# A fused retention-attention and gated-FFN block: POOL held off the first normalisation, separate bank waits, other orders of the splits, last output in 384 and 128 columns

## The edit

POOL waits for all four xn of sequence 0 before it splits the FFN weights. DVE makes xT_lo(0) before `has_lo`, which is now a maximum over three columns, and PE counts with one matmul between the queries and the keys. Chunk 1 of gate waits for q alone, and of up for k. ACT rounds chunk 2 of h before the next sequence's query sigmoid, in all sequences. In the last sequence the split of chunk 1 goes from DVE to POOL. The last output is made and stored in 384 and 128 columns, and ACT stores the second part.

```diff
+        OUT_PARTS = [slice(0, T - P), slice(T - P, T)]
+        def store_last(engine, i):
+            engine.wait_ge(y_ready, B + i)
+            engine.dma_start(out[B - 1][:, OUT_PARTS[i]],
+                             y_out[(B - 1) % 2][:, OUT_PARTS[i]]).then_inc(y_stored[(B - 1) % 2], 16)
...
-            for i, cols in enumerate(HALVES):
-                sp.wait_ge(y_ready, B + i)
-                sp.dma_start(out[B - 1][:, cols], y_out[last][:, cols]).then_inc(y_stored[last], 16)
+            store_last(sp, 0)
...
             rsqrt_var(0)                                   # POOL
+            pool.wait_ge(xn_ready[0], NB)
             for m in range(3):
                 low_ffn(m)
...
                 low_h(b, 0)
+                low_h(b, 1)
                 if b < B - 1:
-                    low_h(b, 1)
                     low_h(b, 2)
...
                 round_h(b, 1)                              # ACT
                 copy_kv(b)
+                round_h(b, 2)
                 if b + 1 < B:
                     sigmoid_q(b + 1)
-                round_h(b, 2)
-                if b + 1 < B:
                     sigmoid_k(b + 1)
+            store_last(act, 1)
...
+            subtract_xT(0)                                 # DVE
             dve.wait_ge(beyond_total_ready, 1)
-            nc.vector.tensor_copy(has_lo[:], ps_a[0:1, 0:1]).then_inc(has_lo_ready, 1)
-            subtract_xT(0)
+            nc.vector.tensor_reduce(has_lo[:], ps_a[0:1, 0:3], mybir.AxisListType.X, ALU.max).then_inc(has_lo_ready, 1)
...
                 if b + 1 < B:
                     subtract_xT(b + 1)
-                else:
-                    low_h(b, 1)
                 gated(b, 2)
...
-            for i, cols in enumerate(HALVES):
+            for i, cols in enumerate(OUT_PARTS):
                 residual(B - 1, out_bank[i], cols, B + i)
...
+            def count_beyond():                            # PE
+                pe.wait_ge(consts_ready, 1)
+                pe.wait_ge(n_beyond_ready, 1)
+                nc.tensor.matmul(ps_a[0:1, 0:3], ones[:], n_beyond[:], start=True, stop=True).then_inc(beyond_total_ready, 1)
...
                     nc.tensor.matmul(bank[:], qk_lo[:, m], xT_hi[b % 2][:], start=False, stop=False)
+                    if m == 0:
+                        count_beyond()
...
                 def gate_up(b, c):
+                    if c == 1:
+                        pe.wait_ge(q_ready, b + 1)
                     weight_product(gate_bank[c], 0, c, x_hi, x_lo).then_inc(gate_psum_ready, 1)
+                    if c == 1:
+                        pe.wait_ge(k_ready, b + 1)
                     weight_product(up_bank[c], 1, c, x_hi, x_lo).then_inc(up_psum_ready, 1)
...
-                    return [(ps_o, slice(0, T))] if b < B - 1 else list(zip(out_bank, HALVES))
+                    return [(ps_o, slice(0, T))] if b < B - 1 else list(zip(out_bank, OUT_PARTS))
...
-                    pe.wait_ge(q_ready, b + 1)
-                    pe.wait_ge(k_ready, b + 1)
                     gate_up(b, 1)
...
-            warm_up(2)
-            pe.wait_ge(consts_ready, 1)
-            pe.wait_ge(n_beyond_ready, 1)
-            for m in range(3):
-                mm = nc.tensor.matmul(ps_a[0:1, 0:1], n_beyond[:, m:m + 1], ones[:], start=(m == 0), stop=(m == 2))
-            mm.then_inc(beyond_total_ready, 1)
+            warm_up(1)
```

## The program it belongs to

```python
# x: (8, 512, 128); D = 0.99; blocks of 128 tokens
xn = layernorm(x)
k, q = sigmoid(xn @ Wk + bk), sigmoid(xn @ Wq + bq)
v = xn @ Wv * (1 - D)
a = einsum('bntd,bnsd->bnts', q, k) * decays          # inside each block, lower triangle
y = einsum('bnts,bnsv->bntv', a, v)
kv_blk = einsum('bntd,bntv->bndv', k, v * decays[-1, :, None])
kv = block_decays @ shifted(kv_blk)                   # state carried from block to block
y = (y + einsum('bntd,bndv->bntv', q, kv) * decays[:, :1]) @ Wo
gate, up = xn @ (w_gate / 127).T, xn @ (w_up / 127).T # int32 weights, 384 hidden
out = x + y + (silu(gate) * up) @ (w_down / 127).T
```

## Baseline

| what | value |
|---|---|
| time, median of 3 runs (lowest to highest) | 100.47 us (100.33 to 101.05) |
| the profiled execution: its own time / its span | 100.29 us / 98.5 us |
| granted TensorE clock | 1.0 in all of the span |
| busy: PE / DVE / POOL / ACT | 92.2 / 74.3 / 54.8 / 54.0 us |
| chain that ended last, PE's share | 82% |
| PE's waits by name: first xn (L452), 2 times | 1.0 us in all |
| first `has_lo` (L414) starts, takes | 9.52 us, 0.15 us |
| PE begins the products that follow the branch (L463) | 10.72 us |
| weight load of the first product into ps_q (L481) waits for ACT's qT | 0.69 us, once |
| that product waits for ACT's kT | 0.28 us, once |
| weight loads of L481 wait for POOL's h_lo | 2.3 us in 7 times |

### Its profile

One profiled execution on the slowest core, in us unless ns is written; L12 is line 12 of the kernel. 1 busy time (PEld: TensorE's weight loads), 2 busy tenths in 40 slices (PEclk: granted clock), 3 DMA queues, 4 the chain that ended last, 5 costly groups with the idle time before them and its releaser, 6 DMA issues.

```text
span 98.5 us, 1581 instructions
## 1 busy us (share of the span) xinstructions
PE 92.2 (94%) x540; PEld 75.6 (77%) x540; DVE 74.3 (75%) x173; ACT 54.0 (55%) x98; POOL 54.8 (56%) x85
## 2 busy tenths in 40 slices
PE   3978989999999999999999999999999999999960
PEld 3967579876998589858987798769985898688840
DVE  0686669968898769966996889687996695679940
ACT  3454777472757287636745374727672775357200
POOL 3071897569654965396558855696539663405000
PEclk9999999999999999999999999999999999999999
DMA  2964330000710054003600090006000410020003
GB/s 62 316 235 169 133 124 0 7 0 0 254 69 0 0 161 169 0 0 114 209 0 0 9 306 11 0 0 213 0 0 0 137 76 7 0 87 22 0 7 107
DMA packets 4617, 7.39 MB, mean 75 GB/s; under 512 B 512, under 2 KB 1792, under 8 KB 4608
## 3 DMA queue, kind: packets, MB, share of 16 engines
q1 hardware_dynamic: 4032, 6.75, 20.7%
q10 hardware_dynamic: 576, 0.53, 1.8%
HBM read 5.18 MB, written 2.10 MB: 74 GB/s over the span
## 4 chain that ended last, share of the span: by engine, by line
PE 82%; DVE 5%; DMA 4%; ACT 3%; issue 2%; SPq 1%
PE ps_a L524 7%; PE ps_o L502 7%; PE ps_z L536 6%; PE ps_o L481 6%; PE ps_o L484 5%; PE ps_a L533 5%; PE ps_z L551 5%; DMA ffn_int<-in_ffn_w 4%; PE ps_t L452 4%; PE ps_g L484 3%; PE ps_g L481 3%; PE ps_u L484 3%; PE ps_u L481 3%; PE ps_t L521 3%; PE ps_q L481 2%
## 5 line engine op out<-in xcount | busy, mean ns | idle before, releaser
L228 POOL TENSOR_TENSOR h_lo<-h,h_hi 128x512 fp32r<-128x512 f32 x22 | 28.5, 1294 | 27.4 <-ACT h_hi L273 27.4
L357 DVE SCALAR_TENSOR_TENSOR silu_g<-ps_g,sig_g 128x512 f32<-128x512 f32 x16 | 11.0, 686 | 7.8 <-ACT sig_g L269 7.8
L273 ACT CAST h_hi<-h 128x512 fp32r<-128x512 f32 x24 | 14.7, 613 | 1.2 <-DVE h L363 1.2
L223 POOL TENSOR_SCALAR xn<-xt,minus_mean,rstd 128x128 f32<-128x128 f32 x28 | 12.1, 448 | 1.2 <-issue 1.0
L269 ACT ACTIVATE sig_g<-ps_g 128x512 f32<-128x512 f32 x16 | 9.6, 598 | 5.8 <-PE ps_g L484 5.8
L269 ACT ACTIVATE sig_g<-ps_q 128x512 f32<-128x512 f32 x8 | 4.8, 598 | 13.2 <-PE ps_q L484 13.2
L481 PE MATMUL ps_o<-h_lo,ffn_hi 128*128 128x512 f32 (+1 forms) x24 | 11.4, 473 | 0.0
L363 DVE SCALAR_TENSOR_TENSOR h<-ps_u,silu_g 128x512 f32<-128x512 f32 x16 | 11.0, 686 | 0.3
L261 ACT ACTIVATE qT<-ps_q,qk_f 128x512 f32<-128x512 f32 x8 | 5.5, 688 | 9.3 <-PE ps_q L471 8.7
L334 DVE BATCH_NORM_STATS2 stats<-xt 128x6 f32<-128x128 f32 x32 | 6.9, 277 | 3.2 <-DMA xt<-in_x_tok 3.2
L484 PE MATMUL ps_o<-h_hi,ffn_hi 128*128 128x512 f32 (+1 forms) x24 | 9.2, 382 | 0.0
(11 more groups left out here) (98 smaller groups left out, 212.6 us busy)
## 6 DMA issues: line engine op xcount, KB each, us to landing
xf<-in_x_feat SPq DMA_DIRECT2D x8, 256.0 KB, 2.9
xt<-in_x_tok SPq DMA_DIRECT2D x7, 256.0 KB, 2.7
out_y<-y_out SPq DMA_DIRECT2D x7, 256.0 KB, 2.1
ffn_int<-in_ffn_w SPq DMA_DIRECT2D x3, 192.0 KB, 4.1
out_y<-y_out SPq DMA_DIRECT2D x2, 128.0 KB, 2.2
qk_f<-in_qk_w ACTq DMA_DIRECT2D x1, 129.0 KB, 3.3
decay_c<-in_decay ACTq DMA_DIRECT2D x1, 128.5 KB, 4.5
xt<-in_x_tok ACTq DMA_DIRECT2D x1, 128.0 KB, 2.7
```

The costliest lines, as they stand in the source:

```text
L223: nc.gpsimd.tensor_scalar(xn[p][:, n], xt[b][:, n], minus_mean[p][:, n:n + 1], rstd[p][:, n:n + 1], ALU.add, ALU.mult).then_inc(xn_ready[b ...
L228: nc.gpsimd.tensor_tensor(h_lo[:, c], h[:, c], h_hi[:, c].bitcast(F32), ALU.subtract).then_inc(h_lo_ready[c], 1)
L273: nc.scalar.copy(h_hi[:, c], h[:, c]).then_inc(h_hi_ready, 1)
L357: nc.vector.scalar_tensor_tensor(silu_g[:, c], gate_bank[c][:], SCALE, sig_g[:, c], ALU.mult, ALU.mult).then_inc(silu_ready, 1)
```

## On the chip

The edit cost 2.2% of the run time.

The changed kernel takes 102.88 us (median of 4 runs, 102.47 to 103.05) against 100.59 us (100.33 to 101.05) before: the ratio is 1.0217, 95% interval 1.0167 to 1.0267. The changed kernel is slower, by about 2.3 us in the medians; the two profiled executions, 103.05 and 100.29 us, have spans of 101.2 and 98.5 us. The granted clock is 1.0 in both.

The account below looks back on a forecast made before the run. PE was taken to bound the kernel from the first queries to the last sequence, with chains through DVE, ACT and POOL at the ends. Gains 0.3 + 0.4 + 1.1 + 0.5 = 2.3 us gave 98.2 us, range 97.5 to 101.9.

Parts of the forecast that it names:

- Rounding at once removes it: 7 x 0.16 = 1.1 us: Sequences 0 to 6: rounding chunk 2 of h at once ends PE's wait for POOL's late split, 1.1 us gained.
- The other side: Sequences 0 to 6: POOL's split shuts out L376 for 1.30 us; about 102.0 us, nearly even odds, slower by over 1% 0.35.
- The stall: Sequences 0 to 6, if L376 is shut out: state at 83.6, PE stalls some 0.45 us and wins back 0.16.
- the other gains: Gains outside the early rounding: prologue 0.3 us, gate product of sequence 0 0.4 us, last residual and store 0.5 us.
- The prologue: Sequence 0's start: POOL held off brings xT_hi 0.7 us earlier; the branch behind has_lo keeps back part, 0.3 us gained.
- The separate waits for queries and keys: Sequence 0: the gate product waits for q alone, about 0.4 us more gained.
- The last sequence: Last sequence: last residual shrinks from 256 columns to 128 and its store no longer queues on SP, 0.5 us together.
- little comes of it: Last sequence: gated(7, 2) no longer stands behind DVE's split, but POOL's split holds the state sums; little gain.

## Afterwards

### Why the prediction was wrong

The change made the kernel slower, 102.88 us against 100.59. The main cause is the line that moves ACT's rounding of chunk 2 of h ahead of the next query sigmoid. It lets POOL start the next h_lo split 0.02 us before DVE starts the second state sum, and the sum then waits for the whole split: 1.40 us instead of 0.29, in seven of eight sequences, and PE stands until it is done. That line alone on the kernel before gave 102.99 us (ratio 1.0259), the change without it 99.98 us, and the change with POOL made to wait for the sum 98.94 us.

- The forecast. It was 98.2 us, in a range of 97.5 to 101.9, with 0.54 on faster; measured were 102.88 us. PE used to wait in each sequence for POOL's late split of chunk 2, at a cost taken as 0.16 us. The step that failed is "Rounding at once removes it: 7 x 0.16 = 1.1 us". The 0.16 us does exist: with the rounding early and POOL made to wait for the state sum, a sequence took 10.33 us, and 10.49 with the rounding late. But in the kernel as changed the split starts ahead of the state sum and shuts it out, and the term has the opposite sign, 7 x 0.36 = 2.5 us lost.
- The other side was named and its mechanism was right. The prediction said that with h rounded at once POOL would start at about 82.17 us of the trace before and the sum at 82.22, and that, if the sum was shut out, the time would be about 102.0 us. The choice between the two outcomes was wrong: a lead of 50 ns was called nearly even odds, and the starts came 0.02 us apart with POOL first in every one of the seven sequences. In such a tie the measured latencies should decide. In the trace before, POOL's start follows ACT's end by 0.08 us in all 22 splits (0.077 to 0.083), and the second sum starts 1.47 to 1.48 us after POOL's start on chunk 1 in all seven sequences: with so little scatter, the worked-out lead of 50 ns for POOL was no toss-up.
- The size of that side was small by 0.9 us, and the range ended at 101.9, below even the 102.0 of that side. The 102.0 also does not follow from the prediction's terms: 100.47 + 7 x (0.45 - 0.16) is 102.5, and less the other gains of 1.2 us 101.3. Two terms were off. The stall, taken as 0.45 us a sequence, was 0.54: PE's six products with kv and the state end at 86.91 us where at the usual pitch, from 85.70, they would end at 86.37. Less the 0.16 won back, that is 0.38, against the measured 0.36. And the other gains, taken as 1.2 us, came to about 0.3: the change without the early rounding took 99.98 us, the kernel before 100.29 beside it.
- The prologue, forecast as 0.3 us gained, gave none: its edits alone measured 1.0013 (0.9987 to 1.0039). The first step is right: with POOL held off, DVE's four xn take 1.12 us instead of 1.82, and no one of them over 346 ns. But xT_hi did not come 0.7 us earlier. It started at 8.54 us instead of 8.63, and at 8.92 in a run with the old prologue in which x arrived as late as here. PE's first transposition, still behind warm-up products, started at 7.21 us, 0.27 after the first xn was done, and the four followed one another by 0.33 to 0.36 us. And has_lo, the value that PE's branch reads, which was to move little, now stands behind xT_lo and behind a count placed among PE's query and key products: it starts at 10.14 us instead of 9.52 (9.81 in that other run). PE goes on 1.05 us after its end in both kernels. So the branch, not xT_lo, sets the start of the first product behind it.
- The separate waits for queries and keys in sequence 0, forecast as 0.4 us, bring next to nothing. PE did start the gate product of chunk 1 1.49 us after the first product behind the branch, xT_lo with the query weights (12.83 - 11.34), instead of 1.94 (12.66 - 10.72). But the next stage waits for DVE, whose first silu waits for ACT's three sigmoids in a row. From that first product to the first masking it is 4.32 us after (15.66 - 11.34) and 4.36 before (15.08 - 10.72). In the later sequences the rest of the change is worth 0.02 us each (10.49 us against 10.52); which of its edits gives that was not tried.
- The last sequence, forecast as 0.5 us, gives about 0.2, and all of it where the forecast had "little comes of it". From the masking to the start of z, DVE's scaling of ps_z, it takes 4.36 us (96.18 - 91.82) instead of 4.56 (93.27 - 88.71) (4.36 in all three traces with this part of the change, 4.56 in all three without), although, as foreseen, POOL's split of chunk 1 held up the first state sum there: 0.92 us instead of 0.28. The output in 384 and 128 columns with a store from ACT shows no gain. From z's end to the end of the span it is 4.3 us in the changed kernel and 4.2 in two others with the same stores; with equal halves, both stored by SP, it is 4.5 in the kernel before but 4.2 in two others. DVE's last residual did shrink, from 0.42 us to 0.28.

The account of the two spans then closes: 0.58 us later at the first masking, 2.53 over the sequences, 0.20 back before z and 0.22 behind it, which other executions do not repeat, makes 2.7 us. Of the 0.58, about 0.3 is the prologue's edits: a run with the old prologue and x arriving as late as here (3.50 us, here 3.53) reached the masking at 15.38 us and not 15.66. The rest goes with the earlier loads in the profiled execution of before, which had x at 3.21 us and its first xn at 6.31. The changed prologue has not been seen to gain from early loads: in four traces, with x at 3.14 to 3.53 us and the first xn at 6.45 to 6.77, it reached the masking between 15.63 and 15.69. The timed ratio of the prologue's edits alone does not resolve that 0.3.

### What to carry to other kernels

Work that is moved earlier on one engine can land on another's small instruction that stands just ahead of PE. Before moving it, look at what the consumer's engine (here POOL) will overlap at its new time, and search the trace for that pair already overlapping: a DVE instruction with its operands in SBUF that is sometimes several times its usual length, and ends with a POOL instruction, is the sign. The kernel before had it already, in the first state sum: 0.80 us beside POOL's split in seven sequences, and 0.28 in the last, where no POOL instruction runs beside it. No view of waits shows it, since it counts as busy time. Where both must run, order them so that the short one goes first; one semaphore wait, which by itself only delays POOL, took the kernel here from 102.88 to 98.94 us.

### What the runs showed of the hardware

In the pairs seen here, DVE and POOL shut each other out for whole instructions, and this is not a slowdown in proportion to the overlap. The second state sum, whose recorded start is 0.02 us after that of POOL's split, ends 0.15 us after the split, and so it goes in all seven sequences, with durations within 10 ns of each other. The other way round, POOL's rstd (the inverse standard deviation) of sequence 0 starts 0.04 to 0.09 us behind the start of DVE's qk_lo, ends 0.89 us after the end of qk_lo in all six traces, and takes 1.22 to 1.27 us where those of the other sequences take about 1.01; two rows of the trace before:

```profile
4.88 0.43 DVE L406 TENSOR_TENSOR qk_lo<-qk_f,qk_hi 128x256 fp32r<-128x256 f32 x1
4.94 1.26 POOL L214 TENSOR_TENSOR rstd<-var_eps,minus_half 128x4 f32<-128x4 f32 x1
```

Not every DVE instruction is held up. Those with an operand in PSUM are untouched: h (L368) ran at 0.68 us under the same split at 83.52 us, and the others of its size took 0.66 to 0.69 us beside POOL or alone. Nor were two kinds that read only SBUF, the statistics (0.26 to 0.27 us beside POOL, 0.27 to 0.29 alone) and the maximum over integer weights (0.52 to 0.55 beside POOL, 0.54 alone). In the changed prologue a DVE comparison on 3 elements a partition took 0.60 us instead of 0.17 while POOL split weights; the rows of the changed kernel:

```profile
7.79 1.00 POOL L238 TENSOR_TENSOR ffn_lo<-ffn_f,ffn_hi 128x384 fp32r<-128x384 f32 x1 [1.31 <-DVE xn L352]
...
8.20 0.60 DVE L417 TENSOR_SCALAR n_beyond<-largest 128x3 f32<-128x3 f32 x1
```

It ends at 8.80 us, POOL at 8.79. Holding POOL off the normalisation thus moved the collision to the comparison behind it, here with no cost, since the count waits for the query products anyway. The Trainium skill, page "SBUF — State Buffer", section "SBUF: two separate sides", says that DVE and GpSimd share one port pair, that it is an exclusive lock, and that whichever instruction starts first has it while the other fully blocks; a DVE operation with two SBUF inputs is among those that it names. By that rule, the trace agrees: with a lead of 0.02 us POOL went on for its 1.28 us and the state sum, which has two SBUF inputs, waited for all of it.

That a lead as short as 0.02 us decides was not expected. It is a lead by recorded starts, and the profile's spans on POOL are rough; what does not hang on it is that the block came in every sequence with POOL recorded first (0.018 to 0.024 us) and in none with POOL made to wait. The other surprise is the branch: in all six traces, PE's first product behind it starts 1.05 us after the value that the branch reads is written, with the write between 9.66 and 10.29 us. What that time is spent on was not tried.
